# A four-layer megakernel: row 1's router, the weight turning, the up product and the fillers are put elsewhere

## The diff under test

In the head of the second MoE pass the quantization of the fp4 weights is cut into halves that are placed apart (`dve_grid_half`), gate and up ones before row 1's router, and the router's logits, choice and combination on VectorE go ahead of `dve_gate` of units f+9 and f+10. The weights are turned in three parts (gate, up, down) instead of in one place near the end of the pass, and GpSimd writes the quantized gate and up weights ahead of row 1's root. At the end of the pass row 0's y is copied ahead of the gelu of unit n-3, and fillers stand between the last down products. In the fp4 layers the up product is no longer copied by ScalarE: VectorE multiplies from its bank, in two halves, and gate and up have two banks each. The block maxima are taken before the root is waited for. In the attention the 30 fillers become 67, in four groups behind four waits.

```diff
+    def dve_grid_half(self, dve, h):
+        if h == 0:
+            dve.wait_ge(self.rounds, 1)
+            dve.scalar_tensor_tensor(self.sum[:, :, :], self.round[:, :, :], 1.5 * ONE_BIT, self.v[:, :, :],
+                                     ALU.max, ALU.subtract).then_inc(self.step, 1)
+        else:
+            dve.wait_ge(self.step, self.grid_at(0, 1))
+            dve.scalar_tensor_tensor(self.q[:, :, :], self.round[:, :, :], 1.5 * ONE_BIT, self.sum[:, :, :],
+                                     ALU.max, ALU.subtract).then_inc(self.step, 1)
...
-    def pe_turn(self, pe):
-        full = len(self.moe.units) - 2 * self.moe.TAIL
-        pe.wait_ge(self.moe.a_done, self.moe.routed(full))
-        pe.wait_ge(self.QG.out_done, 1)
-        for n in range(6):
+    def pe_turn_half(self, pe, n):
+        if n == 0:
+            pe.wait_ge(self.QG.out_done, 1)
+        else:
+            pe.wait_ge(self.moe.a_done, self.moe.routed(self.moe.first[1] + self.moe.HEAD))
+        for i in range(3):
...
     def dve_xscale(self, dve, c):
         self.ln.dve_centre(dve, c)
         dve.wait_ge(self.ln.xn_done, c + 1)
+        self.QX.dve_maxima(dve, c, self.blocks(self.ln.xn[:, c % 2, :, :]))
         dve.wait_ge(self.ln.rstd_done, c + 1)
-        self.QX.dve_scale(dve, c, self.blocks(self.ln.xn[:, c % 2, :, :]),
-                          self.ln.rstd[:, c % 2, :].unsqueeze(2).to_broadcast([P, CT, P // BLK]))
+        self.QX.dve_of_maxima(dve, c, self.ln.rstd[:, c % 2, :].unsqueeze(2).to_broadcast([P, CT, P // BLK]))
...
-    def act_gate_up(self, act, c, j):
-        for n, (dst, bank, func) in enumerate(((self.SG, self.g_bank, ACT.Silu), (self.UP, self.u_bank, ACT.Copy))):
...
+    def act_silu(self, act, c, j):
+        t = CT * c + j
+        act.wait_ge(self.gu_ready, 2 * t + 1)
+        wait(act, self.u_read, t - 1)
+        act.activation(self.SG[:, j, :], self.g_banks[j][:, 0:INTER], ACT.Silu).then_inc(self.g_read, 1)
+    def dve_h(self, dve, c, j):
+        t = CT * c + j
+        dve.wait_ge(self.g_read, t + 1)
+        dve.wait_ge(self.gu_ready, 2 * (t + 1))
         if c:
-            self.QH.wait_divided(eng, c - 1)
-        eng.tensor_tensor(self.H[:, :, :], self.SG[:, :, :], self.UP[:, :, :], ALU.mult)\
+            self.QH.wait_divided(dve, c - 1)
+        dve.tensor_tensor(self.H[:, j, :], self.SG[:, j, :], self.u_banks[j][:, 0:INTER], ALU.mult)\
...
 # pe_program
         moe.pe_weights(pe, f + 8)
+        fp4w.pe_turn_half(pe, 0)
+        moe.pe_logits(pe, 3)
         moe.pe_down(pe, f + 6)
-        moe.pe_logits(pe, 3)
-        self.pe_keep(pe, 7, 2)
         moe.pe_gate_up(pe, f + 9)
         moe.pe_gate_up(pe, f + 10)
         moe.pe_down(pe, f + 7)
+        fp4w.pe_turn_half(pe, 1)
...
+        fp4w.pe_turn_down(pe)                # behind unit f + 14
...
-        fp4w.pe_turn(pe)                     # was ahead of unit n - 9
...
-        for g in range(n - 4, n):
-            moe.pe_down(pe, g)
+        moe.pe_down(pe, n - 4)
+        moe.pe_down(pe, n - 3)
+        self.pe_keep(pe, 2, 2)
+        moe.pe_down(pe, n - 2)
+        self.pe_keep(pe, 2, 5)
+        moe.pe_down(pe, n - 1)
...
+        pe.wait_ge(diff.summed, 1)
+        self.pe_keep(pe, 5, 20)
+        pe.wait_ge(diff.w_done, 1)
+        self.pe_keep(pe, 5, 16)
         pe.wait_ge(diff.pv_done, 1)
-        self.pe_keep(pe, 5, 30)
+        self.pe_keep(pe, 5, 15)
+        pe.wait_ge(diff.a_done, 1)
+        self.pe_keep(pe, 5, 16)
 # act_program
+        moe.act_hi(act, f + 6)
         moe.act_xt(act, 3)
         moe.act_split_x(act, 3)
-        moe.act_hi(act, f + 6)
         moe.act_hi(act, f + 7)
+        fp4w.act_half(act, 0)
+        moe.act_exp(act, 2)
+        moe.act_hi(act, f + 8)
         moe.act_gelu(act, f + 9)
-        moe.act_hi(act, f + 8)
-        moe.act_exp(act, 2)
         moe.act_gelu(act, f + 10)
         moe.act_hi(act, f + 9)
+        fp4w.act_half(act, 1)
...
         moe.act_y(act, 2)
+        moe.act_gelu(act, n - 3)             # was ahead of act_y
+        moe.act_hi(act, n - 4)
 # dve_program
         ret.dve_causal(dve, 1, 3)
+        fp4w.QG.dve_grid_half(dve, 0)
         moe.dve_gate(dve, f)
...
         ret.dve_z(dve, 1)
+        fp4w.QG.dve_grid_half(dve, 1)
...
         moe.dve_gate(dve, f + 8)
+        fp4w.QD.dve_grid_half(dve, 0)
         moe.dve_split_x(dve, 3)
+        moe.dve_logits(dve, 2)
         moe.dve_weigh(dve, f + 8)
-        fp4w.QG.dve_grid(dve, 0)
-        moe.dve_logits(dve, 2)
+        moe.dve_choose(dve, 2)
+        moe.dve_combine(dve, 2)
         moe.dve_gate(dve, f + 9)
-        moe.dve_choose(dve, 2)
         moe.dve_gate(dve, f + 10)
-        moe.dve_combine(dve, 2)
+        fp4w.QD.dve_grid_half(dve, 1)
         moe.dve_gate(dve, f + 11)
-        fp4w.QD.dve_grid(dve, 0)
 # pool_program
+        fp4w.pool_gate_up_out(pool)
         moe.ln.pool_rstd(pool, 3)
-        for g in range(f + 4, f + 9):
+        for g in range(f + 4, f + 11):
             moe.pool_lo(pool, g)
-        fp4w.pool_gate_up_out(pool)
```

More of the change, by code:

```diff
@@ L1179, in __init__ @@
         self.moe = moe
-        self.d, self.banks = d, (env.banks[2], env.banks[3], env.banks[7])
+        self.d, self.banks = d, (env.banks[7], env.banks[3], env.banks[2])
         self.wgu = self.sb("gate_up", [P, 6, P])
@@ L1219, in pool_down_out, with pe_turn_down @@
         self.QD.out(pool, 0, self.d_q)
-    def pe_turn(self, pe):
-        full = len(self.moe.units) - 2 * self.moe.TAIL
-        pe.wait_ge(self.moe.a_done, self.moe.routed(full))
-        pe.wait_ge(self.QG.out_done, 1)
-        for n in range(6):
-            m = KT[n % 3]
-            ins = pe.transpose(self.banks[n // 3][:, (n % 3) * P:(n % 3) * P + m], self.qgu[0:m, n, :],
+    def pe_turn_half(self, pe, n):
[4 more added lines that the diff above has]
+        for i in range(3):
+            m = KT[i]
+            ins = pe.transpose(self.banks[n][:, i * P:i * P + m], self.qgu[0:m, 3 * n + i, :],
                                self.env.ident[0:m, 0:m])
         ins.then_inc(self.turned, 1)
+    def pe_turn_down(self, pe):
         pe.wait_ge(self.QD.out_done, 1)
@@ L1235, in pe_turn, with act_half, act_down @@
         ins.then_inc(self.turned, 1)
[L1237 to L1241, removed]
+    def act_half(self, act, n):
+        act.wait_ge(self.turned, n + 1)
+        act.activation(self.env.wguT[:, n, :], self.banks[n][:, 0:INTER], ACT.Copy).then_inc(self.copied, 1)
+    def act_down(self, act):
+        act.wait_ge(self.turned, 3)
         for n in range(3):
@@ L1255, in __init__ @@
         self.weights = weights
-        self.g_bank, self.u_bank, self.x_bank, self.o_bank = env.banks[2], env.banks[3], env.banks[4], env.banks[0]
+        self.x_bank, self.o_bank = env.banks[4][:, 0:CN], env.banks[4][:, CN:]
+        self.g_banks, self.u_banks = (env.banks[2], env.banks[5]), (env.banks[3], env.banks[0])
         self.h_banks = (env.banks[6], env.banks[7])
@@ L1264, in __init__ @@
         self.SG = self.sb("silu", [P, CT, INTER])
-        self.UP = self.sb("up", [P, CT, INTER])
         self.H = self.sb("h", [P, CT, INTER])
@@ L1270, in __init__ @@
         self.gu_ready = self.sem("gu_ready")
-        self.gu_read = self.sem("gu_read")
+        self.g_read, self.u_read = self.sem("g_read"), self.sem("u_read")
         self.padded, self.hq_first = self.sem("padded"), self.sem("hq_first")
         self.moe_added = weights.moe.added
-        self.h_done, self.own_h_done = self.sem("h_done"), self.sem("own_h_done")
         self.h_turned = self.sem("h_turned")
@@ L1282, in blocks @@
         return t[:, :, :].rearrange("p t (b k) -> p (t b) k", k=BLK)
[L1284 to L1289, removed]
     def dve_xscale(self, dve, c):
@@ L1325, in pe_gate_up @@
             pe.wait_ge(self.xt_done, c + 1)
-        for n, bank in enumerate((self.g_bank, self.u_bank)):
-            k = 2 * (CT * c + j) + n
-            wait(pe, self.gu_read, k - 1)
+        t = CT * c + j
+        for n, (bank, read) in enumerate(((self.g_banks[j], self.g_read), (self.u_banks[j], self.u_read))):
+            wait(pe, read, t - 1)
             pe.matmul(bank[:, 0:INTER], self.XT[:, j * P:(j + 1) * P], self.env.wguT[:, n, :],
                       start=True, stop=True).then_inc(self.gu_ready, 1)
-    def act_gate_up(self, act, c, j):
-        for n, (dst, bank, func) in enumerate(((self.SG, self.g_bank, ACT.Silu), (self.UP, self.u_bank, ACT.Copy))):
[L1334 to L1342, removed]
+    def act_silu(self, act, c, j):
[4 more added lines that the diff above has]
+    def dve_h(self, dve, c, j):
+        t = CT * c + j
+        dve.wait_ge(self.g_read, t + 1)
+        dve.wait_ge(self.gu_ready, 2 * (t + 1))
         if c:
-            self.QH.wait_divided(eng, c - 1)
-        eng.tensor_tensor(self.H[:, :, :], self.SG[:, :, :], self.UP[:, :, :], ALU.mult)\
-            .then_inc(self.own_h_done if c in self.OWN else self.h_done, 1)
+            self.QH.wait_divided(dve, c - 1)
```

(81 more changed lines are left out.)

## What the kernel has to compute

```python
x = x + 0.5 * moe(layernorm(x))       # 15 experts, top 3, and a shared one of width 256, GEGLU
x = x + retention(layernorm(x))       # 8 heads, decay mask, group norm, gate
x = x + 0.5 * moe(layernorm(x))       # the same weights as the first
x = x + 0.5 * fp4_ffn(layernorm(x))
x = x + diff_attn(layernorm(x))       # over the 8 heads of one token
x = x + 0.5 * fp4_ffn(layernorm(x))   # the same weights

def fp4_ffn(x):                       # fp4() rounds in blocks of 16 along the last axis
    h = silu(fp4(x) @ fp4(w_gate).T) * (fp4(x) @ fp4(w_up).T)      # 128 -> 352
    return fp4(h) @ fp4(w_down).T                                  # 352 -> 128

def fp4(x):
    scale = max(absmax(block) / 6, 1e-12)
    return nearest_of(0, .5, 1, 1.5, 2, 3, 4, 6)(abs(block) / scale) * sign * scale
```

## Baseline

| | |
|---|---|
| median of 3 runs | 232.94 us (232.7 to 246.1) |
| the profiled execution's own time | 233.42 us |
| its span, slowest of 8 cores | 231.6 us (228.9 to 231.6) |
| busy: PE, PEld | 190.2 us (82%), 134.7 us (58%) |
| busy: DVE | 185.2 us (80%) |
| busy: ACT, POOL | 106.2 us (46%), 74.6 us (32%) |
| mean granted clock of TensorE, by core | 0.934 to 0.948 |

### One profiled run, no edit

The page is one execution under the profiler, slowest core; times in us unless marked ns, Lnnn a source line. Parts: engine busy times, 40 slices in busy tenths (PEclk is TensorE's granted clock), DMA queues, the critical chain, the costliest instruction groups (busy, mean ns, idle before and its releaser), DMA issues.

```text
span 231.6 us, 3420 instructions; the slowest of 8 cores (228.9 to 231.6 us)
## 1 busy us (share of the span) xinstructions
PE 190.2 (82%) x1108; PEld 134.7 (58%) x1108; DVE 185.2 (80%) x444; ACT 106.2 (46%) x231; POOL 74.6 (32%) x85
## 2 busy tenths in 40 slices
PE   8789998999999988394999975998883069968984
PEld 2467775995776777393988973444551024433453
DVE  5897999688878697879667669887849989989781
ACT  2785876474656355422564763343245003134321
POOL 4226979665301073445446444100120000110000
PEclk9999999999999999979799998599999659999999
DMA  4999100000000000000000000000000000000000
GB/s 92 231 298 310 62 3 1 0 3 0 0 3 3 0 3 0 1 0 4 0 0 3 0 0 0 3 3 0 0 0 0 0 3 0 0 0 1 0 23 25
DMA packets 4434, 6.22 MB, mean 27 GB/s; under 512 B 576, under 2 KB 3008, under 8 KB 4416
## 3 DMA queue, kind: packets, MB, share of 16 engines
q1 hardware_dynamic: 4416, 6.00, 9.1%
HBM read 5.74 MB, written 0.26 MB: 26 GB/s over the span
## 4 chain that ended last, share of the span: by engine, by line
DVE 29%; PE 18%; issue 7%; ACT 4%; POOL 2%; POOLq 0%; DVEq 0%; ACTq 0%
PE bank L94 4%; PE bank L96 3%; PE bank L95 3%; PE bank L1329 2%; DVE diff_value_products L1552 2%; DVE diff_products L1506 2%; DVE diff_a L1560 2%; DVE diff_scores L1513 2%; DVE fp_h_power L1157 2%; DVE fp_h_v L1154 1%; DVE fp_hq L1367 1%; PE bank L1402 1%; DVE moe_gated L648 1%; PE bank L629 1%; PE bank L1644 1%
## 5 line engine op out<-in xcount | busy, mean ns | idle before, releaser
L675 POOL TENSOR_TENSOR moe_act_lo<-moe_act,moe_act_hi 128x256 fp32r<-128x256 f32 (+1 forms) x55 | 49.0, 894 | 47.9 <-ACT moe_act_hi L669 47.8
L1644 PE MATMUL bank<-keep 128*128 128x512 bf16 x185 | 50.8, 416 | 11.0 <-DVE diff_value_products L1552 10.0
L636 ACT ACTIVATE moe_gelu<-bank,small 128x256 f32<-128x256 f32 (+1 forms) x55 | 28.8, 524 | 29.2 <-PE bank L96 28.2
L94 PE MATMUL bank<-moe_xh,fc1h 128*128 128x256 f32 (+1 forms) x110 | 36.6, 333 | 3.4 <-DVE moe_act L648 1.1
L1644 PEld LDWEIGHTS bank<-keep 128*128 128x128 bf16 x185 | 19.0, 106 | 31.5 <-DVE diff_value_products L1552 10.6
L648 DVE SCALAR_TENSOR_TENSOR moe_gated<-bank,small,moe_gelu 128x256 f32<-128x256 f32 (+1 forms) x49 | 26.4, 539 | 12.7 <-ACT moe_gelu L636 11.7
L95 PE MATMUL bank<-moe_xh,fc1l 128*128 128x256 f32 (+1 forms) x110 | 34.3, 312 | 0.0
L96 PE MATMUL bank<-moe_xl,fc1h 128*128 128x256 f32 (+1 forms) x110 | 34.3, 311 | 0.0
L669 ACT ACTIVATE moe_act_hi<-moe_act 128x256 fp32r<-128x256 f32 (+1 forms) x55 | 25.4, 464 | 14.3 <-DVE moe_act L658 12.0
L658 DVE SCALAR_TENSOR_TENSOR moe_act<-moe_gated,small,bank 128x256 f32<-128x256 f32 (+1 forms) x49 | 26.3, 540 | 3.1 <-issue 1.5
L94 PEld LDWEIGHTS bank<-moe_xh,fc1h 128*128 128x128 f32 x110 | 21.7, 197 | 7.8 <-issue 5.7
(11 more groups left out here) (246 smaller groups left out, 338.7 us busy)
## 6 DMA issues: line engine op xcount, KB each, us to landing
load_fc<-in_fc1T SPq DMA_DIRECT2D x3, 384.0 KB, 8.6
load_fc<-in_fc1T SPq DMA_DIRECT2D x3, 256.0 KB, 7.3
load_attn<-in_attnW SPq DMA_DIRECT2D x1, 576.0 KB, 13.3
ret_rope<-in_rope SPq DMA_DIRECT2D x1, 512.0 KB, 10.0
load_fc<-in_fc2T SPq DMA_DIRECT2D x1, 448.0 KB, 11.8
fp4w_gate_up<-in_wgu SPq DMA_DIRECT2D x1, 384.0 KB, 9.2
load_fc<-in_fc2T SPq DMA_DIRECT2D x1, 320.0 KB, 9.3
X<-in_x SPq DMA_DIRECT2D x2, 128.0 KB, 2.7
```

What stands on the lines that cost most here:

```text
L94: pe.matmul(out, w_hi, x_hi, start=start, stop=False, skip_group_check=skip)
L636: act.activation(self.GS[:, g % self.GATES, 0:u.w], self.g_bank(g), ACT.Gelu, bias=self.env.b1[:, u.slot, 1:2]).then_inc(self.gelu_done, 1)
L675: pool.tensor_tensor(self.AL[:, g % self.RING, 0:w], self.A[:, g % self.ACTS, 0:w], self.AH[:, g % self.RING, 0:w].bitcast(F32), ALU.subtr ...
L1644: pe.matmul(self.env.banks[bank][:, 0:4 * P].rearrange("p (k n) -> p k n", k=4), ident, ident.unsqueeze(1).to_broadcast([P, 4, P]), start= ...
```

## Expected

Each stretch had its own limit: VectorE's router holding up TensorE, then TensorE, then VectorE in the fp4 layers. 2.5 - 0.5 + 0.5 + 1.3 + 2.3 = 6.1 us, a little kept back: 227.2 us, range 224.8 to 230.4 us.

## Measured

New time over old: 0.9581, so faster.

The kernel after the change takes 223.78 us (median of 4 runs, 223.53 to 232.78) against 232.88 us before. The ratio is 0.9581, with a 95% interval of 0.9529 to 0.9633. One run of each kernel, the highest, was disturbed and is not in the ratio.

What follows compares the result with a forecast made beforehand.

Steps and rivals of the forecast that it cites:

- router's wait: Head of the second MoE pass: both weight passes move earlier, so row 1's router starts about 2.5 us sooner; 2.5 us gained.
- early passes over the weights: Same head: second pass exceeds its gap and GpSimd's output pass comes ahead of row 1's root; 0.5 us taken back.
- clock: Two dips of the clock row around the head: less idling may save part of one, 0.5 us.
- turning and earlier y: Rest of that pass, TensorE nearly full: most weight transposes leave it, row 0's y is copied earlier; together 1.3 us.
- fp4 layers: VectorE is the limit: maxima fill a gap, 0.43 us for each of two rows; up product, 0.75 us twice; 2.3 us.
- attention: Fillers behind the attention's sums raise the clock where VectorE alone sets the end; given nothing.
- The way to no gain: Head's order delays gates and GpSimd's low parts, fillers hold up last down products, router's gain is spent; ends at 233.5 us.

Runs made afterwards that it cites:

- fillers alone: The kernel before with nothing but fillers added (4, 8, 10 and 3, where TensorE idled in the second pass): 231.73 us, ratio 0.9919.
- the head's order and fillers: The kernel before with the second pass's head changed (weights quantized early in halves, row 1's router ahead of old units) plus 2 and 6 fillers: 227.57 us.
- the head alone: The kernel before with the change's order between units f and f+11, without turning in parts, earlier y or new fp4 layers: 230.51 us, ratio 0.9872.
- The kernel with the old fillers: The kernel after without its 7 fillers between last down products and 67 in the attention, the 30 old ones put back: 224.39 us, ratio 0.9624.

## Afterwards

### Why the prediction was right in its direction and too small

The main cause of the measured gain is the new order in the head of the second MoE pass. With the router's order, the early quantization of the weights and the reordered high parts put in alone, the time from row 1's retention to its combine weights fell from 16.72 to 13.12 us (12.80 in the whole change), and the kernel took 230.51 us, a ratio of 0.9872. The rest of that pass, up to row 0's statistics for the fp4 layer, gave 2.85 us in the whole change and the fp4 layers 2.73 us. The forecast had the three places right and the sum too small: 6.1 us, shaded to 5.7, where 9.1 were measured. The step that failed first is the price of the router's wait, 2.5 us where about 3.5 were measured; the clock and the rest of the pass were priced too low as well, and 0.5 us were charged for early passes that cost nothing. The terms, with stage times as medians over the 8 cores:

| term | forecast | measured |
|---|---|---|
| router's wait | 2.5 us | about 3.5 us |
| early passes over the weights | -0.5 us | 0 |
| clock | 0.5 us | 1.25 us |
| turning and earlier y | 1.3 us | about 2.1 us |
| fp4 layers | 2.3 us | 2.73 us |
| attention | 0 | -0.08 us |

The measured terms add to about 9.5 us. The time up to row 1's retention came out 0.6 us longer, nearly all of it in code ahead of every edit, so the stages show 8.8 us.

- **The router's wait was mis-sized.** The forecast took the two early passes off VectorE's way to the router and counted 2.5 us, by waits of TensorE of 2.47 and 0.84 us for the combine weights. It passed over a third wait just ahead of them. Before, the down product of unit f+6, the seventh of the pass, started after 2.25 us of idle time, since ScalarE took row 1's x before that unit's high part, and TensorE's logits of row 1 stood behind it. The change puts the high part ahead of row 1's x on ScalarE, and the logits ahead of the down product on TensorE. That product then starts 5.94 us behind the end of row 1's retention where it was 7.32, VectorE takes the logits at 6.52 us instead of 9.40, and has the combine weights at 9.98 us instead of 14.63. On the core of the page TensorE's idle time there went from 7.1 us in four waits (1.52, 2.25, 2.47, 0.84) to 3.3 us in two (1.52, 1.74), and two fillers at half clock left with it. The router's stage fell by 3.92 us. With fillers alone it took 16.28 us, so 0.44 us are the clock's and 3.48 the order's; 3.19 of these came with the head's order and fillers that kept the clock full (13.09 us), and where the last 0.29 come from is not shown. How the order's gain divides between its moves was not run.
- **The early passes cost nothing.** The forecast took 0.5 us back for a pass longer than its gap and for GpSimd's output pass ahead of row 1's root. The 2.2 us around the second early pass are the same in both kernels, and from row 1's retention to its normalized x it is 2.23 us in both, so GpSimd's pass doesn't delay the root either. From row 0's retention to row 1's, with both early passes in between, it is 18.86 us before and 18.91 after as a mean of the cores, with the same two values in both kernels: about 18.7 us on most cores and about 19.35 on two before and three after. So they cost 0.05 us at most.
- **The clock was mis-sized.** On the core of the page, the kernel before had two stretches at a granted clock of about 0.5 (1.2 GHz). With nothing but 25 fillers added (matmuls whose results nobody reads), the clock was 1.00 (2.4 GHz) on all cores, and the router's stage and the rest of the pass fell by 0.44 and 0.81 us. The forecast had 0.5 us for both. The Trainium skill, in "TensorE: Matmul & The Clock Gate", section "Terms", puts the penalty at the throttled time times one minus the clock's share. Over the four windows of 2 us before, at 0.52, 0.63, 0.58 and 0.57, that rule gives an estimate of 3.4 us for one core. On that core the fillers gave 2.6 us, and on two cores with one dip of 3.4 us, for which the rule gives an estimate of 1.7 us, they gave 0.2 us. The measurement decides: TensorE was held up by VectorE in part of that time. As the time is that of the slowest core, the clock's share of the 9.1 us may be above the median's 1.25 us.
- **The router's new order alone doesn't keep the clock up.** With the head alone the clock fell to 0.50 at about 103 to 106 us on five of 8 cores, behind a wait of 2.05 us, and held on three with the same wait. The dip cost about 1.0 us (30.6 us for the rest of the pass against 29.6). In the whole change the gate and up weights are turned around that stretch, the wait is 1.74 us and the clock holds on all 8 cores, and so it does in both kernels that differ from it only in the copy of y or in the late fillers. With the head's order in the old kernel and 8 fillers where the change turns the weights, the clock was 1.00 on all cores and the rest of the pass 0.9 us shorter. The turning in parts therefore seems to pay in two ways, as work moved out of a full stretch and as work in an idle one; the forecast counted only the first. No run turned the weights in parts with the rest of the old kernel, so the second is argued.
- **The rest of the pass was mis-sized.** The forecast gave 1.3 us for the turning and the earlier y together. With y copied late again in the new kernel this stage took 28.58 us against 27.49, so the y alone is 1.09 us, almost the whole 1.23 us that TensorE waited: in a stretch where TensorE is otherwise full, a wait is worth nearly its length. About 1.07 us is left for the turning, by difference between two kernels, both at full clock in the head (29.65 us with the head's order and fillers in the old kernel, 28.58 in the new kernel with the late y). Of it 0.85 us of transposes less 0.33 us for those that stay, and a wait of 0.28 us of TensorE behind ScalarE's five copies, are seen in the trace before; the last 0.3 us are not assigned.
- **The fp4 layers were nearly right.** The maxima ahead of the root and the product from the bank closed both waits, 0.65 and 1.03 us. Alone in the old kernel the two layers gave 2.62 us. The forecast took 0.43 us for the maxima of each of two rows and 0.75 us for each of two products. In each layer the time from row 1's statistics to its scale factor fell by 0.5 us (2.41 to 1.90 in the first), while row 0's grew by 0.08 us, since it had no such wait; the time from row 0's product to row 1's fell by 0.85 us (4.45 to 3.60).
- **The new second layer depends on the clock.** On three of 8 cores, the slowest among them, the clock fell to 0.50 in its first 6 us, and it took 22.78 to 23.04 us against 22.27. So 0.55 us of this layer's gain is missing on the slowest core. The forecast had no such term, and in the kernel before no core had the dip there.
- **The fillers in the attention and at the end of the pass were right at nothing.** They hold the clock at 1.00 instead of 0.50 in the attention, and it takes 34.61 us with them and without. The kernel with the old fillers took 224.39 us against 223.78, with intervals that overlap. The 0.08 us by which the attention grew come with the fp4 layers, since it took 34.61 us too with those alone changed.
- **The way to no gain did not come.** The forecast feared that late gates and low parts on TensorE's path would spend the router's gain, ending at 233.5 us. The gates behind the router are later and TensorE waits 1.74 us for one of them, but this replaces waits of 2.25, 2.47 and 0.84 us.

### What to carry to other kernels

Add up every wait of the engine that sets the stage, from one fixed instruction to the next, before giving a reordering its price: the wait that was left out here was nearly as long as the one that gave the change its name. In a stretch where TensorE is full, a wait or a piece of moved work is worth about its whole length; where another engine sets the end, as in this attention, even a doubled clock was worth nothing. Before charging a pass for being longer than its gap, look at whether the work behind it has slack. Independent TensorE work does well in the idle stretch ahead of a full one: it leaves the full one, and it may hold the clock. Where the total is the slowest of 8 cores, judge a small edit by the time between two instructions within each core, and look at the single cores beside the median.

### What the runs showed of the hardware

- The same wait of TensorE doesn't always end in the same clock. With the head alone the clock fell to 0.50 behind a wait of 2.05 us on five cores and stayed at 1.00 behind 2.04 to 2.05 us on three. Before, all 8 cores had a wait of 2.25 us, and on two of them the clock fell only 6 to 9 us later, around the next one. Behind 1.74 us with 1.5 us ahead (after) it stayed at 1.00 on all 8. The two levels seen are 0.50 and 1.00.
- Where the clock falls differs between the cores of one run. In the kernel before, the core of the page had two dips of about 3.5 us, 99.0 to 102.5 us and 109.3 to 112.7 us, and another core one of about 6.8 us, 105.3 to 112.1 us.
- What a dip costs depends on where it falls: 3.4 us at half clock cost 0.2 us where VectorE held TensorE up, and 10 us of it in the attention cost nothing.
- The time up to row 1's retention, with the same code in it but for two passes of about 1 us in idle places, ran from 89.9 to 92.5 us over the cores and kernels. The clock may be part of it, which is not shown: the slowest core of the kernel after stood at 0.50 from about 10 to 17 us, but in the kernel before the core of the page had no such dip and was not among its fastest there. The stages behind it repeat within about 0.1 us across cores where the clock is full.
- VectorE reads the up product from its bank at hardly any extra price: two halves of 352 elements take 0.94 us, the whole from SBUF took 0.89 us.
